# Two tiles for the bf16 parts of Q and K, the maxima's transposes in the score banks, and hand-written bodies two and three

## The chip, the cores and the metric
The kernel runs on one core of one Trainium2 chip. The metric is the device time of a launch in microseconds: 1466.98 us, the median of three runs (1466.23 to 1468.59). The profile is of a further run of 1465.31 us, of which 1463.6 us are the span of the core.

## The reference, cut to what matters
Two layers over 32 sequences of 256 tokens with 256 channels; each sequence has a context of 77 tokens.

```python
# layer 0: 16 heads of 16 channels
q, k, v = split(x @ w_attn + b_attn)                       # self attention, causal
w  = softmax(where(causal, q @ k.T / 4, -1e5))
ck, cv = split(ctx @ w_attn[:, 256:] + b_attn[256:])       # cross attention, padding mask
cw = softmax(q @ ck.T / 4 + mask * -1e5)
a  = 0.5 * ((w @ v) @ w_oproj + (cw @ cv) @ w_oproj) + b_oproj
n  = layernorm(x + a)
h  = layernorm(n + gelu(n @ w_fc + b_fc) @ w_mproj + b_mproj)
# layer 1: one head, keys and values are the context
X   = h + softmax(h @ ctx.T / 16) @ ctx
out = relu(X @ W1.T + b1) @ W2.T + b2 + X
```

## The kernel before
**Pipeline of six ages.** The program is written out in full: 38 bodies, and body i works on up to seven sequences at once. Sequence i is projected (age 0), sequence i-1 has its row scores computed for the maxima (age 1), sequence i-2 its numerators and products (age 2), i-3 output projection, first norm and the MLP (3), i-4 second norm and the scores of layer 1 (4), i-5 the rest of layer 1 (5), i-6 is stored (6). In each body every engine runs a list of steps in an order written by hand, `do(age, step, index)`. It is the same list in every body; steps whose sequence does not exist are left out. So the first bodies are thin: body 0 only projects sequence 0, body 1 adds its row scores, body 2 its numerators and products.

**Q and K.** `project` leaves Q and K in PSUM (L438). ScalarE rounds them to bf16 (high part, L757), VectorE takes the rest (L960), ScalarE rounds that (middle, L763), and GpSimd takes the lowest part (L1185). All three parts lie in one tile `qk_p`. From it SP's DMAs (`spread`, L289) copy ten pieces into `stack[s.par]`: three for the middle part, five for the high one, two for the low one, 16 partitions each. A scores matmul contracts over the 98 or 102 rows of this stack. The stack exists twice, by the parity of the sequence; `qk_p` exists once, so that `project_high` of the next sequence waits for the high pieces of the one before (`stack_hi`), `project_mid` for the middle ones, `project_low` for the low ones.

**Maxima.** `row_scores` fills 18 banks a sequence (L488, L494, L500). For 12 of them VectorE adds the causal mask in PSUM (`mask_rows`, L987), then takes the row maxima (`row_max`, L1006). After the last, `max_transposes` turns the maxima on TensorE into row 0 of `o_bank` (L509), ScalarE and VectorE split them in two (L785, L1012), and SP copies them into the stack (`max_rows`, L285). Only then may `numerators` of that sequence start (L525), in the next body. `products` (L558) needs GpSimd's `split` (L1201), and each quad of heads must wait until VectorE's `norm` (L1019, L1026) has emptied `o_bank` of the quad before.

**Banks.** Row scores and numerators take turns in banks 0 to 2, by the table TURNS; other uses share banks 3 to 5. `take` makes TensorE wait for the reader of the last use of a bank.

**Start.** SP first issues the loads of inputs and of some weights, then the mask's way through DRAM. After the stack copies of sequence 0 follow eight rows of ones for both stacks and 14 weight loads (`constant_rows`, `other_weights`).

Of the kernel before, what the change touches and what calls it, by code (L numbers as in the profile page):

```python
# [58 lines left out]
N_SCORE = 3  # L59

# [7 lines left out]
        ("num", 16, 2), ("num", 18, 2), ("row", 9, 1), ("row", 12, 1), ("row", 15, 1)),  # L68
# [4 lines left out]
    "o": (("pv", 0, 2), ("pv", 1, 2), ("pv", 2, 2), ("pv", 3, 2), ("max", 0, 1)),  # L73
# [19 lines left out]
def build(nc, x, xcT, ctx_t, ctxT, mask, w_qk, b_qk, w_v, b_v, w_o, b_o, w_fc, b_fc, w_m, b_m,  # L93
          g1r, g1, be1r, be1, g2, be2, w1T, b1, w2T, b2, out):
    ctx = ExitStack()
    with ctx:
# [25 lines left out]
        causal = sb("causal", [P, 4, P], BF16)  # L122
        half_pow = sb("half_pow", [P, TB])
# [14 lines left out]
        qk_p = sb("qk_p", [P, 3, GROUPS, COLS], BF16)  # L138
# [61 lines left out]
        stack_hi, stack_mid, stack_low = sem("stack_hi"), sem("stack_mid"), sem("stack_low")  # L200
# [30 lines left out]
        def run(eng, body, before):  # L231


            def python_body(i):
                if i in before:
                    before[i]()
                body(lambda age: Seq(i - age, (i - age) // 2, (i - age) % 2, age) if 0 <= i - age < B else None)

            for i in range(B + DEPTH):
                python_body(i)  # L240
# [25 lines left out]
        def _(sp):  # L266
# [20 lines left out]
            def spread(s, part_, places, done):  # L287
                for slot, lo, hi in places:
                    sp.dma_start(stack[s.par][slot * HD:(slot + 1) * HD, :, lo:hi],  # L289
                                 qk_p[:, part_, :, lo:hi]).then_inc(done, 16)  # L290

            def stack_high(s):
                wait(sp, t_ready, T_BANKS * (s.n - 1))
                if s.n == 0:
                    sp.wait_ge(dve_clear, 1)
                    sp.wait_ge(pool_clear, 1)
                if s.n == 1:
# [3 lines left out]
                             ).then_inc(stack_hi, 16)  # L301
                sp.wait_ge(qk_hi, 4 * (s.n + 1))
                spread(s, 0, PLACES[0], stack_hi)

            def stack_middle(s):
                wait(sp, t_ready, T_BANKS * (s.n - 1))
                sp.wait_ge(qk_mid, s.n + 1)
                spread(s, 1, PLACES[1], stack_mid)

            def stack_lowest(s):  # L310
                wait(sp, t_ready, T_BANKS * (s.n - 1))
                sp.wait_ge(qk_low, s.n + 1)
                spread(s, 2, PLACES[2], stack_low)
                if s.n == 0:
                    constant_rows()
                    other_weights()
# [15 lines left out]
            def constant_rows():  # L332
                sp.wait_ge(const_dve, N_CONST_DVE)
                sp.wait_ge(pool_clear, 3)
                for p in range(2):
                    for r in range(2):
                        for row, col, width in ((2 * r, COL_K, S), (2 * r + 1, COL_C, SE)):
                            sp.dma_start(stack[p][ROW_MAX + row:ROW_MAX + row + 1, :, col:col + width],
                                         ones[0:1, 0:width].rearrange("p (o c) -> p o c", o=1)
                                         .broadcast_to([1, H, width])).then_inc(const_dma, 16)  # L340
# [6 lines left out]
            def other_weights():  # L347
                loads = [(wfc[:, :, :], w_fc), (bfc[:, :], b_fc), (wm[:, :, :], w_m), (w1s[:, :, :], w1T), (b1s[:, :], b1),
                         (w2s[:, :, :], w2T), (b2s[:, :], b2), (g1s[:, :], g1), (be1s[:, :], be1), (g2s[:, :], g2),
                         (be2s[:, :], be2), (g1b[:, :], g1r.partition_broadcast(P)),  # L350
# [3 lines left out]
                assert len(loads) == N_LOADS  # L354
# [16 lines left out]
            run(sp, body, {0: masks_out})  # L371
# [4 lines left out]
        def _(pe):  # L376
# [38 lines left out]

            def take(s, use, idx=0):

                turns = TURNS["o" if use in ("pv", "max") else BANK_OF[use, idx]]
# [899 lines left out]
```

## Time and profile before

| | before |
|---|---|
| median of three runs | 1466.98 us |
| the profiled execution: time, span | 1465.31 us, 1463.6 us |
| TensorE busy | 1384.1 us (95%) |
| VectorE, ScalarE, GpSimd busy | 1106.3 (76%), 931.8 (64%), 1024.1 (70%) |
| mean granted TensorE clock | 0.973 of full speed |
| TensorE's clock in 40 slices of 36.6 us | 7679 in the first four, then 9, an 8 in the last |

A busy TensorE row counts overlapping, pipelined matmuls; a row of 95% says that little time passes without any matmul under way, not that the engine is at its peak. The clock has two levels, 2.4 GHz (1.00) and 1.2 GHz (0.50); a number between is a mean over a stretch. Bodies can be found in the trace by TensorE's L438 (the first step of a body) and L509 (the last).

### The profile page before, as it was taken

What the parts mean: (1) busy time and instruction counts of PE and PEld (TensorE: products, weight loads), DVE (VectorE), ACT (ScalarE), POOL (GpSimd) and SP (SyncE); (2) the same over time, 40 slices, a digit from 0 to 9 for tenths busy, and PEclk for the clock granted to TensorE, in tenths of its full rate; (3) what the DMA queues carried; (4) which work ended last, traced back from release to release, by engine and by line L of the source; (5) the groups of instructions that cost most, each with busy time, mean ns of one, the idle gap of its engine ahead of it and who ended that gap; (6) DMA issues with size and microseconds to landing.
All of it is one profiled execution on the core that took longest, in us unless ns stands there. A gap on an engine that the chain in (4) does not pass through costs nothing.

```text
span 1463.6 us, 34292 instructions
## 1 busy us (share of the span) xinstructions
PE 1384.1 (95%) x13316; PEld 1179.3 (81%) x13316; DVE 1106.3 (76%) x2574; ACT 931.8 (64%) x1857; POOL 1024.1 (70%) x561
## 2 busy tenths in 40 slices
PE   3679999999999999999999999999999999999886
PEld 2457788888888888888888888888888888887775
DVE  3577777878887787788777878887787888877641
ACT  1235766666677666667766666777666667766652
POOL 5167777777876777788677777877777778777750
PEclk7679999999999999999999999999999999999998
DMA  7964445665544566645446665544566655445000
GB/s 99 154 63 56 61 57 72 80 80 63 61 67 65 66 80 80 72 55 70 64 63 78 80 80 55 68 67 66 66 80 80 78 52 70 65 56 63 21 20 15
DMA packets 106752, 98.32 MB, mean 67 GB/s; under 512 B 10496, under 2 KB 85216, under 8 KB 106336
## 3 DMA queue, kind: packets, MB, share of 16 engines
q1 hardware_dynamic: 106592, 96.15, 52.0%
q8 instruction: 106, 1.74, 0.7%
q14 instruction: 54, 0.44, 0.2%
HBM read 28.72 MB, written 8.40 MB: 25 GB/s over the span
## 4 chain that ended last, share of the span: by engine, by line
PE 86%; DMA 5%; DVE 4%; SPq 1%; POOL 1%; issue 1%; ACT 1%; DVEq 0%; ACTq 0%; POOLq 0%
PE bank L599 15%; PE bank L611 13%; PE o_bank L558 9%; PE bank L438 7%; PE bank L525 4%; DMA stack<-mTl 4%; PE bank L460 4%; PE bank L654 4%; PE bank L664 4%; PE bank L532 4%; PE bank L488 4%; PE bank L580 3%; PE bank L566 3%; PE bank L500 3%; PE bank L464 2%; PE bank L528 2%
## 5 line engine op out<-in xcount | busy, mean ns | idle before, releaser
L1201 POOL TENSOR_TENSOR pf<-pf 128x2560 f16<-128x2560 f32 x128 | 570.5, 4457 | 6.1 <-ACT pf L802 0.6
L802 ACT ACTIVATE pf<-bank 128x512 f32<-128x512 f32 (+1 forms) x640 | 349.8, 593 | 89.5 <-PE bank L532 43.1
L1006 DVE TENSOR_REDUCE mx<-bank 128x2 f32<-128x512 f32 (+3 forms) x576 | 363.2, 650 | 19.6 <-PE bank L500 15.9
L1195 POOL TENSOR_SCALAR_AFFINE_SELECT pf<-pf 128x1024 f32<-128x1024 f32 x128 | 140.0, 1094 | 296.7 <-ACT pf L802 296.7
L599 PE MATMUL bank<-nT,wfc 128*128 128x256 f32 x1024 | 248.3, 385 | 1.1 <-DVE o_sb L1087 1.1
L611 PE MATMUL bank<-wm,hid 128*128 128x256 f32 x1024 | 245.4, 383 | 0.0
L987 DVE TENSOR_TENSOR bank<-bank,causal 128x256 f32<-128x256 f32 (+1 forms) x384 | 193.0, 518 | 65.5 <-PE bank L488 63.4
L611 PEld LDWEIGHTS bank<-wm,hid 128*128 128x128 f32 x1024 | 187.1, 190 | 25.9
L599 PEld LDWEIGHTS bank<-nT,wfc 128*128 128x128 f32 x1024 | 184.3, 190 | 21.5 <-issue 1.4
L836 ACT ACTIVATE hid<-bank,bfc 128x256 f32<-128x256 f32 x256 | 105.9, 467 | 102.1 <-PE bank L599 101.7
L558 PE MATMUL o_bank<-vp,pf 128*128 128x49 bf16 (+1 forms) x5120 | 164.0, 185 | 1.8 <-POOL pf L1201 1.8
L558 PEld LDWEIGHTS o_bank<-vp,pf 128*128 128x128 bf16 (+3 forms) x5120 | 155.3, 97 | 5.5 <-POOL pf L1201 2.9
L438 PE MATMUL bank<-xcs,wqk 128*128 128x256 f32 (+1 forms) x512 | 147.4, 422 | 5.7 <-DMA bqk<-in_b_qk 5.7
L1026 DVE TENSOR_TENSOR tmp<-o_bank,rden 128x192 f32<-128x192 f32 x512 | 147.8, 354 | 4.4
L1034 DVE TENSOR_REDUCE att<-tmp 128x128 f32<-128x768 f32 x128 | 120.4, 941 | 0.1
L438 PEld LDWEIGHTS bank<-xcs,wqk 128*128 128x128 f32 x512 | 92.6, 196 | 25.5 <-DMA bqk<-in_b_qk 5.7
L525 PE MATMUL bank<-stack 102*128 102x256 bf16 x512 | 90.0, 278 | 18.2 <-DMA stack<-mTl 15.5
L757 ACT ACTIVATE qk_p<-bank,bqk 128x256 bf16<-128x256 f32 (+1 forms) x128 | 61.4, 505 | 71.1 <-DMA stack<-qk_p 53.2
L1205 POOL TENSOR_TENSOR rstd<-ve,half_pow 128x2 f32<-128x2 f32 x64 | 44.7, 699 | 78.3 <-DVE nmu L1063 78.3
L488 PE MATMUL bank<-stack 98*128 98x256 bf16 x512 | 94.2, 276 | 4.2 <-DVE mx L1006 3.6
L960 DVE SCALAR_TENSOR_TENSOR qk_r<-bank,bqk,qk_p 128x256 f32<-128x256 f32 (+1 forms) x128 | 63.8, 520 | 44.5 <-ACT qk_p L757 44.5
L532 PE MATMUL bank<-stack 102*77 102x256 bf16 x512 | 90.2, 278 | 2.5 <-DVE mx L1006 1.7
(98 smaller groups left out, 2270.1 us busy)
## 6 DMA issues: line engine op xcount, KB each, us to landing
stack<-qk_p SPq DMA_DIRECT2D x128, 166.5 KB, 7.3
stack<-qk_p SPq DMA_DIRECT2D x64, 294.5 KB, 5.1
stack<-qk_p SPq DMA_DIRECT2D x128, 128.0 KB, 6.1
xcs<-in_xc_chan SPq DMA_DIRECT2D x32, 333.0 KB, 2.9
xt<-in_x_tok SPq DMA_DIRECT2D x32, 256.0 KB, 3.8
out<-o_sb SPq DMA_DIRECT2D x32, 256.0 KB, 4.0
ct<-in_ctx_tok SPq DMA_DIRECT2D x32, 77.0 KB
cTt<-in_ctx_chan SPq DMA_DIRECT2D x32, 77.0 KB
```

What stands on the lines that cost most here:

```text
L438: mm = nc.tensor.matmul(at("project", step)[:, e * width:(e + 1) * width], wqk[:, k, which, g, :], xcs[s.par][:, k, 0:width], start=e == 0 ...
L488: mm = nc.tensor.matmul(o[:, a, :], st[0:R, h, COL_Q + P:COL_Q + S], st[0:R, h, COL_K:COL_K + S], start=a == 0, stop=a == 1, skip_group_ch ...
L525: mm = nc.tensor.matmul(t[:, e * S:(e + 1) * S], st[0:ROWS, h, COL_K:COL_K + P], st[0:ROWS, h, COL_Q:COL_Q + S], start=first, stop=last, s ...
L532: mm = nc.tensor.matmul(t[0:SE, e * S:(e + 1) * S], st[0:ROWS, h, COL_C:COLS], st[0:ROWS, h, COL_Q:COL_Q + S], start=first, stop=last, ski ...
L558: mm = nc.tensor.matmul(ob[:, qb, u * HV:(u + 1) * HV], w, vp[s.par][0:rows, blk, QH * q + h4, :], start=first, stop=False, skip_group_che ...
L599: mm = nc.tensor.matmul(dst[:, e * S:(e + 1) * S], wfc[:, k, f * P:(f + 1) * P], nT[:, k, :], start=e == 0 and k == 0, stop=k == KC - 1, s ...
L611: mm = nc.tensor.matmul(dst[:, t * D:(t + 1) * D], hid[:, f, t * P:(t + 1) * P], wm[:, f, :], start=f == 0 and t == 0, stop=f == FC - 1, s ...
L802: nc.scalar.activation(dst, src, ACT.Exp, scale=HD ** -0.5).then_inc(t_done, 1)
L987: v.tensor_tensor(o, o, later, ALU.add).then_inc(s_masked, 1)
L1006: v.tensor_reduce(dst, src, AX_X, ALU.max, negate=True).then_inc(s_done, 1)
L1026: ins = v.tensor_tensor(tmp[:, t, :, :, e, :], src.rearrange("p h (d k) -> p h d k", k=V_PARTS), rb, ALU.mult)
L1201: g.tensor_tensor(low(pf[q][:, :]), pf[q][:, :], high(pf[q][:, :]), ALU.subtract).then_inc(pl_ready, 1)
```

## The change
**Tiles and semaphores.** `qk_p` becomes two tiles, taken by the parity of the sequence, and `stack_hi`, `stack_mid` and `stack_low` two semaphores each. **Maxima.** Their transposes go to bank 2, in the ring of the scores. In all bodies TensorE now ends with row scores 16 and 17, `up` 3, `max_transposes`, `values` 0, and VectorE takes row maximum 17 ahead of `norm` 3. **Masks.** For sequences 0 and 1 TensorE adds the causal mask by a matmul with a bf16 identity, and VectorE leaves it out. **Start.** The high pieces of sequence 0 go ahead of its middle ones, the rows of ones for stack 0 ahead of both; small weights are loaded at the start, the four big ones in body 2; the value bias on VectorE and most of GpSimd's clears come after the first projection. **Body 2** (the third) has an order of its own on TensorE and VectorE, with all products last, and **body 3** (the fourth) on VectorE and SP: SP copies the maxima of sequence 1 ahead of the stack copies of sequence 2.

```diff
-        qk_p = sb("qk_p", [P, 3, GROUPS, COLS], BF16)
+        qk_p = [sb(f"qk_p{p}", [P, 3, GROUPS, COLS], BF16) for p in range(2)]
-        stack_hi, stack_mid, stack_low = sem("stack_hi"), sem("stack_mid"), sem("stack_low")
+        stack_hi, stack_mid, stack_low = ([sem(f"stack_{n}{p}") for p in range(2)] for n in ("hi", "mid", "low"))
...
 TURNS = {
...
-        ("num", 16, 2), ("num", 18, 2), ("row", 9, 1), ("row", 12, 1), ("row", 15, 1)),
+        ("num", 16, 2), ("num", 18, 2), ("row", 9, 1), ("row", 12, 1), ("row", 15, 1), ("max", 0, 1)),
...
             def project_high(s, step):
                 if step == 0:
-                    wait(act, stack_hi, 16 * HI_LOADS * s.n)
+                    wait(act, stack_hi[s.par], 16 * HI_LOADS * s.half)
...
             def stack_middle(s):
+                if s.n == 0:
+                    high_parts(s)
...
             def stack_lowest(s):
...
                 if s.n == 0:
-                    constant_rows()
-                    other_weights()
+                    sp.wait_ge(pool_clear, 3)
+                    constant_rows(1)
+                if s.n == 1:
+                    big_weights()
...
                 sp.dma_start(mask_dram[:, :, :], mask_p[:, :, :]).then_inc(mask_out, 16)
+                small_weights()
                 sp.wait_ge(mask_out, 16)
...
+            def body_three(age):          # SP
+                do(2, max_rows)
+                do(0, load_x)
+                do(1, stack_middle)
+                do(1, stack_high)
+                do(1, stack_lowest)
+                do(3, load_context)
+                do(2, load_tokens)
...
             def row_scores(s, m):
+                    if s.n < PE_MASKS:    # PE_MASKS = 2
+                        mm = nc.tensor.matmul(o[:, :, P:S], identb[:, :], causal[:, 0:2, :], start=False, stop=True,
+                                              skip_group_check=True)
...
             def max_transposes(s):
-                    mm = nc.tensor.transpose(ob[0:MX, 0, t * P:(t + 1) * P], mx[:, t, :], ident[:, :])
+                    mm = nc.tensor.transpose(at("max", 0)[0:MX, t * P:(t + 1) * P], mx[:, t, :], ident[:, :])
...
                 do(1, row_scores, 16)
+                do(1, row_scores, 17)
                 do(3, up, 3)
-                do(1, row_scores, 17)
-                do(0, values, 0)
                 do(1, max_transposes)
+                do(0, values, 0)
...
             def mask_rows(s, m):
+                if s.n < PE_MASKS:
+                    return
...
                 do(2, row_max, 15)
                 do(2, row_max, 16)
+                do(2, row_max, 17)
                 do(3, norm, 3)
-                do(2, row_max, 17)
                 do(2, max_low)
```

SP's queue from the stack copies of sequence 1 on (`ones` are the rows of ones; `mTh` and `mTl` the maxima; each `stack<-qk_p` one or two pieces). Before, with the maxima of sequence 1 behind the high pieces of sequence 2:

```order
L274 DMA xt<-in_x_tok 128x512
L270 DMA xcs<-in_xc_chan 128x666
L289 DMA stack<-qk_p 16x8x1178
L289 DMA stack<-qk_p 16x16x256
L289 DMA stack<-qk_p 16x16x333
L299 DMA stack<-mask_scratch 2x16x77
L289 DMA stack<-qk_p 16x8x1178
L289 DMA stack<-qk_p 16x16x256 x2
L289 DMA stack<-qk_p 16x16x333 x2
L285 DMA stack<-mTh 2x16x256
L285 DMA stack<-mTl 2x16x256
```

And now, where the big weights are new in this place as well:

```order
L359 DMA wfc<-in_w_fc 128x2048
L359 DMA wm<-in_w_m 128x2048
L359 DMA w1s<-in_w1T 128x512
L359 DMA w2s<-in_w2T 128x512
L276 DMA xt<-in_x_tok 128x512
L287 DMA stack<-mTh 2x16x256 [waits mt_hi]
L287 DMA stack<-mTl 2x16x256 [waits mt_low]
L272 DMA xcs<-in_xc_chan 128x666 [waits v_ready]
L291 DMA stack<-qk_p 16x8x1178 [waits qk_mid,t_ready]
```

The maxima moved ahead of the eight pieces, and of the load of sequence 3.

TensorE at the end of body 2 (third body; the last row scores, `values` of sequence 2, the transposes of the maxima, then body 3 with its projection and the numerators of sequence 1). Before:

```order
L558 MATMUL o_bank<-vp,pf 128x49 x16
L500 MATMUL bank<-stack 128x77 x6
L558 MATMUL o_bank<-vp,pf 128x49 x24
L500 MATMUL bank<-stack 128x77 x10
L460 MATMUL bank<-wv,xcs 128x256 x4
L509 MATMUL o_bank<-ident,mx 72x128 x2
L438 MATMUL bank<-xcs,wqk 128x333 x2
L525 MATMUL bank<-stack 128x256 x4
```

And now:

```order
L520 MATMUL bank<-causal,identb 128x512
L526 MATMUL bank<-stack 128x77 x32
L535 MATMUL bank<-ident,mx 72x128 x2
L480 MATMUL bank<-wv,xcs 128x256 x4
L584 MATMUL o_bank<-vp,pf 128x49 x160
L458 MATMUL bank<-xcs,wqk 128x333 x2
L551 MATMUL bank<-stack 128x256 x4
```

All 160 matmuls of the products stand between the transposes of the maxima and the numerators that need them; the transposes stand ahead of `values`.

## Rows read from the trace of the kernel before
**Rows 1.** Windows in the steady part: engines' busy time, granted clock, DMA share.
```profile
400.00:700.00 300.00, 298.13 (x2930) 257.19 (x2929) 241.19 (x563) 204.44 (x409) 219.68 (x119) 1.00 0.56 69
```
**Rows 2.** Waits of TensorE: us in total, times, longest; last row for 400:700 alone.
```profile
PE bank L525 <- DMA stack<-mTl: 15.5, 12, 6.5
PE bank L464 <- DVE qk_r L960: 15.3, 1, 15.3
...
PE bank L525 <- DMA stack<-mTl: 1.8, 4, 0.9
```
**Rows 3.** Timeline of TensorE at the start: start, duration, line, count, [idle before].
```profile
40.14 0.58 PE L488 MATMUL bank<-stack 98*128 98x256 bf16 x2
...
63.93 0.49 PE L509 MATMUL o_bank<-ident,mx 128*72 128x128 f32 x2
...
68.42 1.04 PE L525 MATMUL bank<-stack 102*128 102x256 bf16 x4 [2.88 <-DMA stack<-mTl]
...
99.67 2.96 PE L460 MATMUL bank<-wv,xcs 128*128 128x256 f32 x8
102.47 0.38 PE L509 MATMUL o_bank<-ident,mx 128*72 128x128 f32 x2
...
110.51 1.04 PE L525 MATMUL bank<-stack 102*128 102x256 bf16 x4 [6.54 <-DMA stack<-mTl]
...
115.70 0.38 PE L488 MATMUL bank<-stack 98*128 98x256 bf16 x2
```
**Rows 4.** Timeline of SP's queue at the start: issues of stack copies and maxima.
```profile
18.19 2.00 SPq L289 DMA_DIRECT2D stack<-qk_p  x3
...
48.34 1.95 SPq L289 DMA_DIRECT2D stack<-qk_p  x3
...
65.61 0.64 SPq L285 DMA_DIRECT2D stack<-mTl  x1
...
89.86 1.88 SPq L289 DMA_DIRECT2D stack<-qk_p  x3
```
**Rows 5.** Chain that ended last: body 3's maxima, then a steady body's.
```profile
104.00 6.47 DMA stack<-mTl
...
613.73 2.76 DMA stack<-mTl
```
**Rows 6.** Timeline of VectorE, then of ScalarE, before the first stack copies.
```profile
7.72 4.50 DVE L940 MEMSET stack<- 6x5328 bf16 x1 [1.17 <-issue]
12.25 2.91 DVE L946 TENSOR_SCALAR hid<-zeros,bvs 128x128 f32<-128x128 f32 x2
...
16.91 1.19 ACT L763 ACTIVATE qk_p<-qk_r 128x1178 bf16<-128x1178 f32 x1 [4.22 <-DVE qk_r L960]
```
**Rows 7.** Windows, all engines: DMA share and GB/s are the last columns.
```profile
27.00:30.00 3.00, 0.00 (x0) 0.00 (x0) 0.00 (x0) 0.00 (x0) 0.00 (x0) 0.50 1.19 94
...
64.00:66.00 2.00, 1.54 (x7) 0.80 (x5) 0.55 (x2) 1.30 (x2) 0.00 (x0) 0.97 0.05 2
...
68.42:102.47 34.05, 29.13 (x297) 21.94 (x297) 25.48 (x57) 15.16 (x26) 27.26 (x11) 0.66 0.53 60
...
110.00:115.00 5.00, 4.49 (x20) 3.52 (x21) 0.00 (x0) 3.13 (x6) 1.58 (x2) 0.50 0.27 66
115.00:147.00 32.00, 29.63 (x339) 24.67 (x338) 27.67 (x64) 18.61 (x34) 28.02 (x14) 0.99 0.51 55
```
**Rows 8.** Windows of VectorE's L987 alone, then of TensorE's L558 alone.
```profile
40.00:62.00 22.00, 6.00 (x12) 0.66 1.08 203
...
68.00:103.00 35.00, 7.26 (x160) 7.00 (x160) 0.67 0.54 62
```
**Rows 9.** Groups by line: VectorE's norm.
```profile
L1026 DVE TENSOR_TENSOR tmp<-o_bank,rden 128x192 f32<-128x192 f32 x512 | 147.8, 354 | 4.4
```
**Rows 10.** Timeline of ScalarE at the end of a steady body.
```profile
610.46 0.84 ACT L836 ACTIVATE hid<-bank,bfc 128x256 f32<-128x256 f32 x2 [3.02 <-PE bank L599]
612.62 0.37 ACT L785 ACTIVATE mTh<-o_bank 32x256 bf16<-32x256 f32 x1 [1.32 <-PE o_bank L509]
```

More of the change, by code:

```diff
@@ L229, in build, with run @@
         block = ctx.enter_context(nc.Block())
-        def run(eng, body, before):
+        def run(eng, body, before, other):
             def python_body(i):
@@ L330, in _, with constant_rows @@
             sp.dma_start(bos[:, :], b_o.partition_broadcast(P)).then_inc(wo_in, 16)
[L332 to L340, printed above, removed]
+            def constant_rows(p):
+                for r in range(2):
+                    for row, col, width in ((2 * r, COL_K, S), (2 * r + 1, COL_C, SE)):
+                        sp.dma_start(stack[p][ROW_MAX + row:ROW_MAX + row + 1, :, col:col + width],
+                                     ones[0:1, 0:width].rearrange("p (o c) -> p o c", o=1)
+                                     .broadcast_to([1, H, width])).then_inc(const_dma, 16)
             def masks_out():
@@ L920, in body @@
                 do(0, value_high, 0)
-            run(act, body, {})
+            run(act, body, {}, {})
         @block.vector
@@ L1147, in body, with body_two, do @@
                 do(1, row_max, 14)
-            run(dve, body, {})
+            def body_two(age):
+                def do(a, step, *args):
+                    s = age(a)
+                    if s:
+                        step(s, *args)
+                do(2, row_max, 15)
+                do(2, row_max, 16)
+                do(2, row_max, 17)
+                do(2, max_low)
+                do(1, value_rest, 0)
+                do(0, project_rest, 0)
+                do(1, mask_rows, 0)
+                do(1, row_max, 0)
+                do(1, mask_rows, 1)
+                do(0, project_rest, 1)
+                do(1, row_max, 1)
+                do(1, value_rest, 1)
+                do(1, mask_rows, 2)
+                do(0, project_rest, 2)
+                do(1, row_max, 2)
+                do(1, mask_rows, 3)
+                do(1, mask_rows, 4)
+                do(1, row_max, 3)
+                do(1, row_max, 4)
+                do(1, mask_rows, 5)
+                do(1, row_max, 5)
+                do(1, mask_rows, 6)
+                do(1, row_max, 6)
+                do(1, mask_rows, 7)
+                do(1, row_max, 7)
+                do(1, mask_rows, 8)
+                do(1, row_max, 8)
+                do(1, mask_rows, 9)
+                do(1, row_max, 9)
+                do(1, mask_rows, 10)
+                do(1, mask_rows, 11)
+                do(1, row_max, 10)
+                do(1, row_max, 11)
+                do(1, row_max, 12)
+                do(1, row_max, 13)
+                do(1, row_max, 14)
+                do(1, row_max, 15)
+                do(1, row_max, 16)
+                do(1, row_max, 17)
+                do(1, max_low)
+                do(2, norm, 0)
+                do(2, add_parts, 0)
+                do(2, norm, 1)
+                do(2, add_parts, 1)
+                do(2, norm, 2)
+                do(2, add_parts, 2)
@@ L1151, in _ @@
+            run(dve, body, {}, {2: body_two, 3: body_three})
         @block.gpsimd
@@ L1251, in body @@
                 do(4, shift, 1)
-            run(pool, body, {})
+            run(pool, body, {}, {})
 N_LOADS = 14
 N_CONST_DMA = 2 * 4
-N_CONST_POOL = 4
+N_CONST_POOL = 6
 N_CONST_DVE = 7
```

236 lines of the change are left out of this document (177 added, 59 removed).

## The prediction
> **What bounds the kernel now.** I read the windows of the steady part first, then the waits of TensorE, then the timeline of the first bodies on each engine. In the steady part TensorE is under way for 298.1 of 300 us at the full clock, and the next engine, VectorE, for 241.2 [rows 1]. There the kernel is TensorE's list of matmuls, and an edit that only frees ScalarE, VectorE or SP is worth nothing. What TensorE waits for lies elsewhere: of its waits for the DMA that brings the maxima, 15.5 us in 12 pieces, 1.8 us fall into those 300 us, and one single wait of 15.3 us for VectorE lies in the start [rows 2]. The reader is to see that the first 116 us hold nearly all there is to win. I name their marks by TensorE's timeline [rows 3]:
> - A, the first row scores of sequence 0: 40.14
> - T1, the transposes of its maxima: 63.93; N1, its first numerators: 68.42
> - T2, the transposes for sequence 1: 102.47; N2, its first numerators: 110.51
> - C, the first row scores of sequence 2: 115.70.
>
> From C on body 3 has its full list, and what C gains the end gains, unless a later body gives it back.
>
> **The stack copies have a price of their own.** By the code a sequence's ten pieces hold 1767 KB (1.81 MB). While they run, the core moves 94 GB/s at a full DMA share [rows 7], so 19.2 us, and with some 2 us of landing (a copy of the maxima by itself takes 2.76 from its issue, its last issue step included [rows 5]) about 21 us from the first issue until all has landed. A range of 19 to 22.5 is what I allow. Row scores need all ten pieces.
>
> The row shows 94 GB/s. The Trainium skill (SBUF — State Buffer, "Door 1: The DMA port swizzle") says that the bandwidth depends on how many ports a transfer's partitions reach, and gives 104 GB/s for 16 partitions; two transfers are not fused. By it each copy would take 17.4 us and C would come 1.8 us earlier; the trace is near it and a tenth slower, and I stay with the trace. It speaks against the change in one point: a second tile doesn't make the copies faster.
>
> **A, from 40.14 to about 36.** Before, SP issues the first copy at 18.19 [rows 4], since VectorE does the value bias (2.91 us from 12.25 on) between its memset, which ends at 12.22, and the rest of the projection, after which ScalarE rounds the middle part from 16.91 [rows 6]. Then the high pieces go, ScalarE's `project_high` of sequence 1 waits for them in the single tile, and VectorE and TensorE's `values` behind it: the wait of 15.3 us. Now the high pieces go first. They need only the memset (12.25). Four rows of ones and the mask's row stand ahead of them, five issues at about 0.6 us (a copy's issue is 2.00/3 = 0.67 [rows 4]), so the first copy issues at 15.3. Middle and low parts are ready by then plus 3 us, in time. All landed: 15.3 + 20.7 = 36.0, and nothing else holds A. Gain 4.1; bounds 2.7 (22 us for the copies) and 5.8 (19). The ten small weight loads, some 5 us of issues, end at about 11.5, before the memset does; moved weights cost nothing.
>
> **T1.** From A to T1 were 23.8 us. VectorE was the limit, and its 12 mask additions cost 6.00 us [rows 8]. Two row-score matmuls take 0.58 us at the low clock [rows 3], so a mask matmul is about 0.3, twelve 3.5; most of it lies beside VectorE, and I charge 1. Before, `values` (99.67 to 102.47 in body 2, so 2.8 us, and somewhat more at the low clock) stood between last scores and transposes and covered VectorE's last maxima; now it is behind, and about 1.5 us of VectorE's tail is open instead, which gives back 2. So 23.8 - 6.0 + 1 - 2 = 17: T1 = 53. Bounds 15.5 and 20.
>
> **N1.** Two things compete. On TensorE: from T1 to N1 were 4.49 us with a wait of 2.88 [rows 3], so 1.6 of work, to which `values` now comes with 2.8 to 3.6: 57.5 to 58.3. On the queue: the eight copies of sequence 1 were issued 8.2 us after A (48.34 against 40.14 [rows 4]), as they wait for its projection; now at 44. Their 1508 KB take 15.8 us, as the fall of the DMA share to 0.05 at 64 shows [rows 7]: to 60. The maxima are issued at T1 + 1.7 (65.61 against 63.93) = 54.7, behind them, and land about 2 us after them. N1 = 62; gain 6.4, bounds 5 and 8.
>
> **T2.** From N1 to T2 were 34.05 us, with TensorE under way for 29.13 [rows 7]. Out of this go the products, 7.26 us [rows 8], and `values`, 2.8; in come 12 mask matmuls, at most 3.5. That leaves 29.1 - 7.3 - 2.8 + 3.5 = 22.5, were there no waits and the clock as before (mean 0.66). VectorE, 25.48 us in the old stretch, loses 6.0 of masks and some 7 of norms and sums: 12.5, nearly all of it behind the first row scores, which come about 5 us after N1 as in body 3 (115.70 against 110.51). VectorE thus can't be done before N1 + 18. I take 22 (range 18, with the full clock, to 26): T2 = 84.
>
> **N2 and C.** After T2, TensorE has `values`, four quads of products with three norms between them that can't be overlapped (4 x 0.354 = 1.4 and a reciprocal [rows 9]), the projection. Transposes and projection are 8.04 - 6.54 = 1.5 [rows 3]: 1.5 + 2.8 + 7.3 + 3 x 1.7 = 16.7, and less at the full clock. N2 = T2 + 13 to 17: the old wait of 6.54 us [rows 3] goes, filled with work, and the copy of the maxima meets no queue. But the copies of sequence 2, issued at 89.86 before [rows 4], 12.6 us ahead of T2, now stand behind the maxima: T2 + 2.6, behind a load of 341 KB (1.7 at the 203 GB/s of a stretch with weight loads [rows 8]). They land at T2 + 2.6 + 1.7 + 20.7 = T2 + 25. TensorE would be at C 5.2 after N2, at T2 + 18 to 22. So a new wait of 3 to 7 us appears, before row scores 0 in body 3, as the successor of the one of 6.54: C = 84 + 25 = 109. Gain 6.7, with bounds 3 and 12.
>
> **The clock.** Before, the clock was at 0.50 for about 5 us after the idle stretch ahead of N2, and full from 115 on [rows 7]. Now the idle stretch lies ahead of C, so the first 5 us after it run at half, which is work of 2.5 us more. Part of this falls on times in which TensorE would wait for VectorE anyway. I charge 1.5 us (0 to 2.5).
>
> **Steady bodies.** The transposes come ahead of `values`, which is 2.8 us at a clock of 0.66, so 1.8 at the full one. ScalarE however now does two gelus (0.84 us) between `up` 3 and the maxima's rounding [rows 10], so the copy is issued 1 us earlier. Beside the two waits of the start (2.88 and 6.54) the waits for it sum to 15.5 - 9.4 = 6.1 us. A copy 1 us earlier covers most waits up to 0.9, the longest in rows 2's 300 us; I take 4 of the 6.1. The bounds are 0 and 6. The second tile takes a wait from ScalarE, which is not the limit: nothing. Bank 2 waits for `max_low` only for numerator bank 2, behind numerators that need the same maxima: nothing. `up` 3 and row scores 17 change places: nothing.
>
> **Sum**, against the profiled execution: 1465.3 - 6.7 (C) + 1.5 (clock) - 4 (steady waits) = 1456.1. The median of the runs shown lies 1.7 us above that execution: 1457.8. Half of the clock's charge and a little of VectorE's waits in body 3 may be relieved by numerators that run ahead there, and I round down to 1457.
>
> **The rivals.**
> - *The stack copies of sequence 2 eat the start.* If body 2 stays at the low clock and ScalarE paces its exponentials, T2 = N1 + 26, copies 22.5, and C lies at 62 + 26 + 27 = 115: gain 1, all lost to the clock. What stays are 3 us of the steady waits: 1464. For it: the mean clock of 0.66 in that stretch; against it: TensorE will wait less there.
> - *A dense body 2.* With few waits TensorE reaches the full clock 5 us after N1 and stays there, as it does from 115 on although VectorE makes it wait now and then. T2 = N1 + 18, copies 19.5, C = 62 + 18 + 24 = 104, a gain of 11.7, less 1.5 and 4 steady: 1452.5.
> - *The maxima come later in the steady bodies.* Their copy lands close to the time at which TensorE wants it: four waits in 300 us, of 0.9 us at most [rows 2]. Were ScalarE's two gelus, or VectorE's last maxima, to delay them by 0.7 us against before, each of 28 bodies would pay 0.5: 14 us, less 5 from the start: 1476. It decides at 1.8 us, by which the transposes come earlier; the gelus take 0.84 of it. Against it: VectorE's row maximum 17 no longer waits for the norm.
> - *No gain in the steady part*, as the waits there have other causes: 1461. A corner of the forecast.
>
> **How the numbers follow.** The forecast with its corner 0.62 (own range 1453 to 1461.5), the eaten start 0.16, the dense body 0.16, late maxima 0.06. A measurement of this kernel can tell about 0.2% (2.9 us) from no change, so faster is below 1464.0. From the first and third case nearly all, from the second half: faster 0.83. Same 0.11, slower 0.06 with what the late maxima and unnamed causes hold. The range takes in both neighbours: 1450.5 to 1465.
>
> **What would show it.** In the profile after: A at 35 to 37, and the wait of 15.3 us for VectorE gone, with one for the stack copies in its place; no L987 equivalent in bodies 1 and 2; N1 at 62; in body 3 no long wait for the maxima, but one of 4 to 8 us for the stack copies ahead of the row scores; C near 109; then bodies as long as before, with fewer waits for the maxima. I am wrong if C is later than 114, if a steady body is over 0.2 us longer than one before, or if the copies take other than 19 to 22.5 us.

## The result, and the profile after

The changed kernel takes 1514.6 us (median of 4 runs, 1507.08 to 1516.07), the one before 1466.73 (4 runs on the same chip, 1466.23 to 1468.59). The ratio is 1.0314, 95% interval 1.0278 to 1.0349: 48 us slower. I had forecast 1457 with a range of 1450.5 to 1465. The time is far outside it, on the other side.

The page of the changed kernel: its span, the shares of the chain that ended last (by engine, then by line), and one group of matmuls (busy us, mean ns).

```profile
span 1512.5 us, 34315 instructions
...
PE 77%; DMA 13%; DVE 3%; SPq 2%; ACT 2%; issue 2%; POOL 1%; DVEq 0%; ACTq 0%; POOLq 0%
PE bank L625 15%; PE bank L637 12%; DMA stack<-mTl 11%; PE o_bank L584 8%; PE bank L458 6%; PE bank L551 4%; PE bank L680 4%; PE bank L690 4%; PE bank L558 4%; PE bank L508 4%; PE bank L606 3%; PE bank L592 3%; PE bank L526 2%; PE bank L517 2%; DMA stack<-qk_p 2%; PE bank L554 2%
...
L637 PE MATMUL bank<-wm,hid 128*128 128x256 f32 x1024 | 255.9, 395 | 0.0
```

The page of before has these for the shares and the group.

```profile
PE 86%; DMA 5%; DVE 4%; SPq 1%; POOL 1%; issue 1%; ACT 1%; DVEq 0%; ACTq 0%; POOLq 0%
...
L611 PE MATMUL bank<-wm,hid 128*128 128x256 f32 x1024 | 245.4, 383 | 0.0
```

The span grew by 48.9 us (from 1463.6), and the DMA's share of the chain from 5% to 13%; the copy of the maxima alone holds 11%. Here is what TensorE waits for in the changed kernel (total, times, longest), then the same windows as in [rows 1].

```profile
PE bank L551 <- DMA stack<-mTl: 49.5, 31, 6.4
PE bank L508 <- DMA stack<-qk_p: 20.4, 2, 16.4
...
400.00:700.00 300.00, 290.10 (x2843) 250.49 (x2842) 234.01 (x549) 198.73 (x397) 214.25 (x118) 0.99 0.53 69
```

Against [rows 2], the wait for VectorE of 15.3 us has gone and a wait for the stack copies has come; that was forecast. But the wait for the maxima went from 15.5 us in 12 pieces to 49.5 in 31: nearly every body now has one. And TensorE is under way for 290.1 of 300 us where it was for 298.1 [rows 1]. The loss is in the steady bodies.

**Where the 48.9 us are.** Take TensorE's timeline at the start, which answers [rows 3].

```profile
37.11 0.58 PE L508 MATMUL bank<-stack 98*128 98x256 bf16 x2 [16.45 <-DMA stack<-qk_p]
...
56.07 0.63 PE L535 MATMUL bank<-ident,mx 128*72 128x128 f32 x2 [1.16 <-DVE mx L1096]
...
67.42 1.04 PE L551 MATMUL bank<-stack 102*128 102x256 bf16 x4 [6.41 <-DMA stack<-mTl]
...
90.78 0.64 PE L535 MATMUL bank<-ident,mx 128*72 128x128 f32 x2 [1.16 <-DVE mx L1096]
...
107.58 0.60 PE L551 MATMUL bank<-stack 102*128 102x256 bf16 x4
...
115.19 0.58 PE L508 MATMUL bank<-stack 98*128 98x256 bf16 x2 [3.95 <-DMA stack<-qk_p]
...
148.00 0.38 PE L535 MATMUL bank<-ident,mx 128*72 128x128 f32 x2
...
155.76 1.03 PE L551 MATMUL bank<-stack 102*128 102x256 bf16 x4 [2.81 <-DMA stack<-mTl]
```

And the last two marks in the kernel before.

```profile
147.49 0.38 PE L509 MATMUL o_bank<-ident,mx 128*72 128x128 f32 x2
...
152.23 0.61 PE L525 MATMUL bank<-stack 102*128 102x256 bf16 x4 [1.51 <-DMA stack<-mTl]
```

In the marks of the prediction: A 37.11, T1 56.07, N1 67.42, T2 90.78, N2 107.58, C 115.19. T2 lies 11.7 us ahead of before, yet C only 0.5, and T3 (the transposes for sequence 2) 0.5 behind. So the start gives nothing, and the account of the loss is:

- the start up to T3: 148.00 - 147.49 = 0.5
- the numerators of body 4: 2.81 - 1.51 = 1.3 more waiting
- the maxima from body 5 on: 49.5 - 6.41 - 2.81 = 40.3 us of waits against 15.5 - 2.88 - 6.54 - 1.51 = 4.6, so 35.7 more
- the clock: the group L637 runs right behind these numerators and takes 255.9 us where it took 245.4 (L611). That is 10.5 us at an unchanged count of 1024.

The sum is 48.0, of 48.9. The clock's part is seen in windows of the changed kernel (granted clock third from the right) around one of the longer waits:

```profile
284.00:288.00 4.00, 1.98 (x10) 1.39 (x8) 1.39 (x3) 0.03 (x1) 0.00 (x0) 1.00 0.65 103
288.00:290.00 2.00, 1.63 (x6) 1.32 (x7) 0.00 (x0) 0.94 (x1) 0.00 (x0) 0.56 1.01 262
290.00:292.00 2.00, 2.00 (x7) 1.62 (x6) 0.00 (x0) 1.42 (x3) 0.00 (x0) 0.59 0.11 41
292.00:294.00 2.00, 2.00 (x18) 1.67 (x17) 1.59 (x5) 1.37 (x3) 0.77 (x1) 1.00 0.00 0
```

TensorE is idle for half of 284 to 288 (its numerators at 288.37 waited 2.38 us for the maxima), and then the clock is near its lower level, 1.2 GHz, for 4 us. From 160 to 1300 us there are five such dips (at 288, 636, 726, 814 and 1076) and the end of a sixth at 160; two more follow at 1380 and 1428 (granted clock 0.57 in 1380:1384 and in 1428:1432). Before is at the full clock in all of these places. Read in windows of 2 us, each full one loses 1.6 to 1.7 us of work at the full clock.

**Why the maxima are late.** SP's queue in one steady body of before, then the piece of the chain that ended last and TensorE's numerators:

```profile
597.54 1.87 SPq L289 DMA_DIRECT2D stack<-qk_p  x3
...
599.99 5.11 SPq L289 DMA_DIRECT2D stack<-qk_p  x5
...
613.73 0.65 SPq L285 DMA_DIRECT2D stack<-mTl  x1
614.49 1.28 SPq L289 DMA_DIRECT2D stack<-qk_p  x2
...
616.54 0.61 PE L525 MATMUL bank<-stack 102*128 102x256 bf16 x4 [0.24 <-DMA stack<-mTl]
```

The same of the changed kernel, with ScalarE's last gelus ahead of its rounding of the maxima:

```profile
661.00 1.88 SPq L291 DMA_DIRECT2D stack<-qk_p  x3
...
663.45 3.22 SPq L291 DMA_DIRECT2D stack<-qk_p  x5
...
674.06 0.84 ACT L921 ACTIVATE hid<-bank,bfc 128x256 f32<-128x256 f32 x2 [3.16 <-PE bank L625]
...
675.89 0.66 SPq L287 DMA_DIRECT2D stack<-mTl  x1
676.65 2.23 SPq L291 DMA_DIRECT2D stack<-qk_p  x2
...
675.89 5.17 DMA stack<-mTl
...
681.10 0.61 PE L551 MATMUL bank<-stack 102*128 102x256 bf16 x4 [1.41 <-DMA stack<-mTl]
```

Count from the first stack copy. Before, the copy of the maxima is issued at +16.19 and takes 2.76 us from there [rows 5]: it lands at +19.0. After, it is issued at +14.89, 1.3 us earlier, as I had forecast (1 us). But it takes 5.17 us and lands at +20.1. An earlier issue is a later landing.

What differs is the queue that it meets. A window of before, then one of after, at the moment of issue (DMA share and GB/s are last):

```profile
613.00:614.00 1.00, 1.00 (x6) 0.76 (x5) 0.97 (x2) 0.93 (x1) 0.00 (x0) 1.00 0.31 22
```

```profile
675.00:676.00 1.00, 1.00 (x6) 0.90 (x5) 0.82 (x2) 0.15 (x1) 0.00 (x0) 1.00 1.20 85
```

Before, the eight high and middle pieces are nearly through when the copy is issued (a share of 0.31). After, the DMA engines are still full with them (1.20), and the two low pieces (SP's x2) are issued 0.76 us behind the maxima, while the earlier ones still drain. The theory for the experiments: *the copy of the maxima, issued into full queues with the low pieces right behind, lands with these; issued when the queues have almost run empty it lands 2.8 us later and ahead of them.* One rival is that the new order of the bodies' end costs by itself, on TensorE or VectorE. Another is that the start, or the two tiles, set something that the steady bodies keep.

### The profile page after: what moved, and what is told of

Its sections match the earlier page's. It is cut to its first block, busy times and chain, and to the rows that moved or that the text cites. A ratio compares the mean times of both kernels' runs of the same rounds, so it can differ in the third digit from the quotient of the medians.

```text
span 1512.5 us, 34315 instructions
## 1 busy us (share of the span) xinstructions
PE 1397.0 (92%) x13340; PEld 1189.1 (79%) x13340; DVE 1093.2 (72%) x2550; ACT 933.1 (62%) x1857; POOL 1025.2 (68%) x563
## 4 chain that ended last, share of the span: by engine, by line
PE 77%; DMA 13%; DVE 3%; SPq 2%; ACT 2%; issue 2%; POOL 1%; DVEq 0%; ACTq 0%; POOLq 0%
PE bank L625 15%; PE bank L637 12%; DMA stack<-mTl 11%; PE o_bank L584 8%; PE bank L458 6%; PE bank L551 4%; PE bank L680 4%; PE bank L690 4%; PE bank L558 4%; PE bank L508 4%; PE bank L606 3%; PE bank L592 3%; PE bank L526 2%; PE bank L517 2%; DMA stack<-qk_p 2%; PE bank L554 2%
## 5 line engine op out<-in xcount | busy, mean ns | idle before, releaser
L637 PE MATMUL bank<-wm,hid 128*128 128x256 f32 x1024 | 255.9, 395 | 0.0
L1077 DVE TENSOR_TENSOR bank<-bank,causal 128x256 f32<-128x256 f32 x360 | 181.0, 518 | 56.2 <-PE bank L508 54.8
L637 PEld LDWEIGHTS bank<-wm,hid 128*128 128x128 f32 x1024 | 194.2, 197 | 28.6
L458 PE MATMUL bank<-xcs,wqk 128*128 128x256 f32 (+1 forms) x512 | 150.9, 430 | 6.4 <-DMA bqk<-in_b_qk 6.4
L551 PE MATMUL bank<-stack 102*128 102x256 bf16 x512 | 90.8, 280 | 50.6 <-DMA stack<-mTl 49.5
L458 PEld LDWEIGHTS bank<-xcs,wqk 128*128 128x128 f32 x512 | 97.3, 200 | 28.8 <-DMA bqk<-in_b_qk 6.4
L551 PEld LDWEIGHTS bank<-stack 102*128 102x128 bf16 x512 | 47.9, 100 | 78.9 <-DMA stack<-mTl 62.0
L1141 DVE TENSOR_TENSOR y<-bank,nb 128x512 f32<-128x512 f32 x32 | 22.1, 692 | 107.6 <-PE bank L637 107.6
## 6 DMA issues: line engine op xcount, KB each, us to landing
stack<-qk_p SPq DMA_DIRECT2D x128, 166.5 KB, 7.3
```

The costliest lines, as they stand in the source:

```text
L458: mm = nc.tensor.matmul(at("project", step)[:, e * width:(e + 1) * width], wqk[:, k, which, g, :], xcs[s.par][:, k, 0:width], start=e == 0 ...
L551: mm = nc.tensor.matmul(t[:, e * S:(e + 1) * S], st[0:ROWS, h, COL_K:COL_K + P], st[0:ROWS, h, COL_Q:COL_Q + S], start=first, stop=last, s ...
L637: mm = nc.tensor.matmul(dst[:, t * D:(t + 1) * D], hid[:, f, t * P:(t + 1) * P], wm[:, f, :], start=f == 0 and t == 0, stop=f == FC - 1, s ...
L1077: v.tensor_tensor(o, o, later, ALU.add).then_inc(s_masked, 1)
```

## The experiments

All ratios are against the kernel before, on the same chip, with 95% intervals. e1 to e4 ran together, then e5 to e8, then e9 and e10.

**e2: the new end of the bodies alone.** The kernel before, with nothing of the change but this (bank 2 for the transposes, and VectorE's row maximum 17 ahead of norm 3, too):

```diff
+                do(1, row_scores, 17)
                 do(3, up, 3)
-                do(1, row_scores, 17)
+                do(1, max_transposes)
                 do(0, values, 0)
-                do(1, max_transposes)
```

> The kernel before, with one part of the change alone: maxima's transposes in bank 2, the new order at the end of every body on TensorE (row scores 17, up 3, transposes, values) and row maximum 17 ahead of norm 3. Theory (the end order makes the maxima's copy early, and early is late): the steady bodies are 1.2 us longer as in the changed kernel, 1505 to 1515. Rival (the second tile or the bodies with an own order are to blame): 1463 to 1469.

It took 1514.89 us, ratio 1.0339 (1.0314 to 1.0363). This one edit has the whole loss. Its trace is that of the changed kernel: TensorE's wait, and one landing in the chain that ended last.

```profile
PE bank L525 <- DMA stack<-mTl: 46.9, 31, 4.2
...
625.32 5.93 DMA stack<-mTl
```

**e3: all but the new end.** The changed kernel, with TensorE's old end of the common bodies.

```diff
+                do(3, up, 3)
                 do(1, row_scores, 17)
-                do(3, up, 3)
+                do(0, values, 0)
                 do(1, max_transposes)
-                do(0, values, 0)
```

> The changed kernel with TensorE's old order at the end of the common bodies (up 3, row scores 17, values, transposes); all else as changed. Theory (end order): the steady loss goes, waits for the maxima under 15 us, 1462 to 1468, what is left of the start's changes. Rival (second tile): stays at 1505 to 1515.

1473.67 us, ratio 1.0052 (1.0032 to 1.0072). 41 us come back, with the waits for the maxima down to 17.7 in 16 pieces and L637 back at a mean of 383 ns. So e2 and e3 agree on the place from both sides. e3 keeps the transposes in bank 2 and VectorE's row maximum 17 ahead of `norm` 3, so these two do not cause the loss; it comes with TensorE's order. The level was a miss: I had expected it to be as fast as before or faster, and it is some 8 us slower. Something in the start costs as well; e5 to e8 look for it.

**e4: two tiles alone.** The kernel before with a tile for each parity and semaphores for each.

```diff
-        qk_p = sb("qk_p", [P, 3, GROUPS, COLS], BF16)
+        qk_p = [sb(f"qk_p{p}", [P, 3, GROUPS, COLS], BF16) for p in range(2)]
```

> The kernel before with the two tiles and their semaphores alone. Theory (end order): no change, 1464 to 1469, since only ScalarE loses a wait. Rival (second tile): without the wait for the high pieces ScalarE and others crowd the DMA or its queue; 1490 to 1515.

1465.09 us, ratio 1.0 (0.9988 to 1.0011): nothing. The wait of 15.3 us for VectorE [rows 2] shrinks to 5.7 and one of 12.5 for the stack copies takes its place:

```profile
PE bank L488 <- DMA stack<-qk_p: 12.5, 1, 12.5
...
PE bank L464 <- DVE qk_r L960: 5.7, 1, 5.7
```

**e1: the low pieces wait for the landing of the maxima.** The changed kernel, with this in SP's common body between `max_rows` and `stack_lowest`:

```diff
+            def max_landed(s):
+                sp.wait_ge(max_in[s.par], 32 * (s.half + 1))
...
                 do(2, max_rows)
+                do(2, max_landed)
                 do(1, stack_lowest)
```

> The changed kernel, with SP waiting in every body but body 3 until the maxima have landed before it issues the two low pieces behind them. Theory (shared landing): a copy of the maxima that is issued while the high pieces still fill the queues lands together with the low pieces issued right behind it, 3 us later than it could; then now it lands some 18.3 us after the first stack copy instead of 20 to 21, TensorE's waits for the maxima fall from 49.5 us to under 15 and the time to about 1480, if the low pieces, now 3 to 4 us later, do not make row scores 0 wait; where they do, each body gives back 1 us and the time is 1500. Rival (queue position): the copy lands late because it stands behind the full queues whatever follows it; then the waits for the maxima stay at 45 to 50 us and the time at 1510 or more.

1492.52 us, ratio 1.0177 (1.0156 to 1.0198), so 22 us faster than the changed kernel, between the two times that I had expected. The waits for the maxima fell from 49.5 to 7.8. But now the row scores wait: 44.4 less the start's 17.1 is 27.3 us in 25 pieces. One of these, 3.72 us at C, is a wait that the changed kernel has too; the others, 1.0 us each, are for the low pieces. TensorE's two waits, then SP's queue, the chain and TensorE in one steady body:

```profile
PE bank L512 <- DMA stack<-qk_p: 44.4, 26, 17.1
PE bank L555 <- DMA stack<-mTl: 7.8, 12, 2.7
...
649.68 1.88 SPq L294 DMA_DIRECT2D stack<-qk_p  x3
...
664.55 0.66 SPq L287 DMA_DIRECT2D stack<-mTl  x1
668.38 1.60 SPq L294 DMA_DIRECT2D stack<-qk_p  x2
...
664.55 3.81 DMA stack<-mTl
...
669.38 4.46 DMA stack<-qk_p
...
674.09 0.38 PE L512 MATMUL bank<-stack 98*128 98x256 bf16 x2 [0.91 <-DMA stack<-qk_p]
```

Issued at the same +14.9 and with nothing behind, the copy lands at +18.7 instead of +20.1. It still takes 3.8 us: it goes through only when the high pieces are through. So issuing it 1.3 us earlier wins 0.3 here, and the low pieces directly behind it cost 1.4. One reservation: SP issues in order, so the wait holds back everything behind the low pieces as well. In the changed kernel's body above, two context loads were issued at 679.72 and 680.11, still ahead of the numerators at 681.10. The 1.4 us are the price of the low pieces and these loads together.

**e10: the same wait in the kernel before.**

> The kernel before with SP waiting in every body for the landing of the maxima before it issues the low pieces. Theory (the low pieces have no slack either: they are wanted 4.6 us after the maxima): the waits for the maxima shrink from 15.5 us to about 8, mostly at the start, and in most bodies a new wait of about 1 us for the low pieces appears ahead of the row scores; 1480 to 1495. Rival (the new end's earlier maxima made the low pieces late in that experiment, not the wait of SP): 1462 to 1468.

1501.92 us, ratio 1.0239 (1.0212 to 1.0267), more than the 1480 to 1495 that I had expected; the waits for the maxima fell to 9.9 us. One body's chain and its row scores, and the waits:

```profile
PE bank L492 <- DMA stack<-qk_p: 33.8, 30, 2.4
...
623.77 2.56 DMA stack<-mTl
...
627.01 4.84 DMA stack<-qk_p
...
632.09 0.38 PE L492 MATMUL bank<-stack 98*128 98x256 bf16 x2 [0.96 <-DMA stack<-qk_p]
```

The low pieces have no slack either, even in the kernel before. Pushing them back by some 2 us costs 1.1 us in nearly every body. So what e1 still loses doesn't come from the changed kernel's start or its order, but from SP's added wait.

**e9: the new end, with the copy put back.** e2, where SP issues the maxima only when the values of the same body are there, as the old order had it of itself.

```diff
+                if s.n + 1 < B:
+                    sp.wait_ge(v_ready, 2 * s.n + 3)
                 for r, (src, done) in enumerate(((mTh, mt_hi), (mTl, mt_low))):
```

> The kernel before with the new end order (the kernel of 1514.9 us), and SP waiting for TensorE's values of the same body before it issues the two copies of the maxima: nothing moves on TensorE, the issue alone is put back by some 1 us, to about where it was before. Theory (an issue into queues that still hold the high pieces is what costs): the copy lands within 3 us of its issue again, TensorE's waits for it fall from 46.9 us to under 20, and the time to 1466 to 1480. Rival (the order of TensorE's and ScalarE's steps costs by itself): the copy comes still later, 1510 to 1530.

1474.49 us, ratio 1.0062 (1.0042 to 1.0082). A kernel that only issues a copy *later* (and with it the low pieces, which SP issues behind it) is 40 us faster than e2. This decides it against the rival: no work moved on TensorE, VectorE or ScalarE between the two. TensorE's waits for the maxima, 25.2 us, are above the 20 that I had expected. TensorE's wait, one body in which the copy is still slow, and SP's queue in the next one, in which nothing waits:

```profile
PE bank L527 <- DMA stack<-mTl: 25.2, 25, 2.8
...
614.24 4.46 DMA stack<-mTl
...
642.08 3.10 SPq L291 DMA_DIRECT2D stack<-qk_p  x3
...
657.79 0.64 SPq L287 DMA_DIRECT2D stack<-mTl  x1
```

The issue lies at +15.71, between the +14.9 of e2 and the +16.19 of before, and so do the waits: 46.9, 25.2, 15.5. It is not all or nothing; at +15.7 some copies take 3.2 us and some over 5. The steady bodies of the six traces, from 160 us on, put together from SP's and TensorE's timelines (28 bodies each; median issue of `mTl` after the first stack copy; the numerators, where they waited for it, after that issue, and their median after the first stack copy):

```
kernel               issued   numerators after the issue   after the first copy   waited
before               +16.19   2.6 to 3.5                   +19.1                   8 of 28
e9 (put back)        +15.71   3.2 to 5.8                   +19.2                  21 of 28
after                +14.88   4.3 to 6.2                   +20.0                  28 of 28
e2 (new end)         +14.88   4.2 to 6.2                   +19.9                  27 of 28
e1 (low held back)   +14.88   3.5 to 4.2                   +19.0                   9 of 28
e10 (before, held)   +16.19   2.6 to 2.8                   +18.9                   3 of 28
```

The numerators show the landing only where they waited for it. The traces also keep the moment at which each DMA engine reports its share of a copy at the copy's semaphore; the last report is the landing. Medians of the same bodies, counted from the first stack copy:

```
kernel               issued   last high piece landed   maxima landed   last low piece landed
before               +16.19   +17.5                    +18.8           +22.5
e10 (before, held)   +16.19   +17.5                    +18.7           +24.3
e9 (put back)        +15.71   +17.7                    +19.1           +22.0
after                +14.88   +17.9                    +20.0           +22.2
e2 (new end)         +14.88   +18.0                    +19.8           +22.3
e1 (low held back)   +14.88   +17.6                    +18.5           +24.0
```

This says more than the theory did, and corrects it. In all 28 bodies of each trace the maxima land behind the last high piece: the earlier issue has at most 0.2 us to win (e1 against e10). The low pieces directly behind cost the early copy 1.4 us (after against e1) and the late one nothing (before against e10). And the maxima do not land together with the low pieces; these come 2.2 us later.

**e5 to e8: what the start's own orders cost.** All four are e3 (the old end) with one to three things more. e5 drops the own orders of the third and fourth body:

```diff
-            run(sp, body, {0: masks_out}, {3: body_three})
+            run(sp, body, {0: masks_out}, {})
...
-            run(pe, body, {}, {2: body_two})
+            run(pe, body, {}, {})
...
-            run(dve, body, {}, {2: body_two, 3: body_three})
+            run(dve, body, {}, {})
```

> The changed kernel with the old end order, and without the own orders of bodies 2 and 3 (every body has the common one). Theory (the own orders only trade the wait for the maxima for one for the stack copies, and the low clock behind it): without them the copies of sequence 2 start at about 86, the numerators of sequence 1 at 106, first row scores of sequence 2 at 112 in place of 115.5, no long idle stretch ahead of them; 1467 to 1470. Rival (the own orders earn what they cost): 1473 to 1477.

e6 is e5 with SP waiting once, ahead of the low pieces of sequence 1, until the maxima of sequence 0 have landed. SP issues in order, so the four big weight loads and the load of x that follow these pieces are held as well:

```diff
+                if s.n == 1:
+                    sp.wait_ge(max_in[0], 32)
                 sp.wait_ge(qk_low, s.n + 1)
```

> As the one before, and in body 2 alone SP waits for the landing of the maxima of sequence 0 before it issues the low pieces of sequence 1. Theory (shared landing): first numerators of sequence 0 at 64.5 in place of 67.2, first row scores of sequence 1 at 70, time 2 to 3 us under the one before, 1464 to 1467. Rival (queue position): no change against it.

e7 is e6 with `PE_MASKS = 0`, so VectorE adds the masks of the first two sequences as before:

> As the one before, with all causal masks on VectorE again. Theory (VectorE limits the row scores of the thin bodies): the transposes of sequence 0's maxima come 6 us later, at about 61 to 62, the numerators at 66, and body 2 loses some us more; 3 to 8 us slower than the one before. Rival (the landing of the copies sets these bodies, whoever adds the masks): within 1.5 us of it.

e8 is e3, own orders kept, with e6's wait:

> The changed kernel with the old end order and the same wait of SP in body 2, own orders of bodies 2 and 3 kept. Theory (shared landing): first numerators at 64.5, everything up to the first row scores of sequence 2 2.5 to 3 us earlier than with the own orders alone (115.5), 1470 to 1472. Rival (queue position): 1473 to 1475.

```
kernel   median    ratio (interval)           T1      N1      T2      C       T3
before   1466.06   1                          63.93   68.42   102.47  115.70  147.49
e3       1473.67   1.0052 (1.0032 to 1.0072)  56.55   67.13   90.42   115.48  149.72
e5       1464.75   0.9987 (0.9976 to 0.9997)  56.66   67.71   101.15  109.17  143.54
e6       1463.88   0.9979 (0.9967 to 0.9990)  57.83   64.11   96.72   109.35  141.13
e7       1463.87   0.9985 (0.9974 to 0.9995)  60.90   65.17   101.97  112.05  145.50
e8       1469.62   1.0020 (1.0009 to 1.0031)  57.92   64.39   88.17   113.09  146.28
```

(The median of before is that of the runs beside e5 to e8; its marks, and those of all the others, are from the profiled executions.) e5 and e6 are the same kernel up to T1 and differ there by 1.2 us, so at these marks a difference of that size between two single executions tells nothing. What follows:

- e5 comes out faster than the 1467 to 1470 that I had expected. The own orders cost, e3 against e5, 8.9 us, and e8 against e6, 5.7. They bring T2 forward by 8.6 to 10.7 us, but they issue the copies of sequence 2 only behind the maxima of sequence 1 (93.4 in e3, 86.8 in e5). These need the queue for 20 us, so C comes 6.3 us later (115.48 against 109.17). That the transposes are early helps nobody.
- Holding SP back once, ahead of the two low pieces and of the four big weight loads that follow them in this body, moves N1 from 67.71 to 64.11 (e5 to e6). The first stack copy's issue in e5, then in e6, and TensorE's row in e6:

```profile
46.66 1.94 SPq L291 DMA_DIRECT2D stack<-qk_p  x3
```

```profile
45.57 1.96 SPq L291 DMA_DIRECT2D stack<-qk_p  x3
...
64.11 0.61 PE L553 MATMUL bank<-stack 102*128 102x256 bf16 x4 [4.77 <-DMA stack<-mTl]
```

  Of the 3.6 us, 1.1 were there before the hold acts: counted from the first stack copy, N1 is at +21.05 in e5 and at +18.54 in e6, so the hold brings 2.5. The start's first maxima had the same illness as the steady ones, but how much of it the low pieces cause and how much the big weights behind them, no run separates. Over the kernel, e6 and e5 are 0.9 us apart, within their spread, where I had expected 2 to 3. With the own orders the hold brings 4.1 us (e8's 1469.62, just below the 1470 to 1472 that I had expected, against e3's 1473.67).
- TensorE's masks bring 1 to 5 us at the marks (e6 against e7) and nothing at the end: 1463.88 and 1463.87. I had expected 3 to 8 us, and missed.
- e6 and e7 are the fastest of all, 2.2 us below before, at the limit of what can be told. The lead of e6 in the profiled executions is 6.4 us at T3 and 3.9 in the span (1459.7 against 1463.6). What takes back the difference wasn't found.

## Why the prediction was wrong, step by step

- **A, forecast 36, measured 37.11.** Right in kind: the first copy was issued at 15.86 and not at 15.3, and the copies took 21.3 us.
- **T1, forecast 53, measured 56.07.** From A it took 19.0 us, where I had 17 with bounds 15.5 and 20. The masks give less than I charged: e7 has T1 3.1 us later than e6 (4.2 later than e5), where I had counted 6.0 - 1 = 5. The new end was to give back 2; e3, with the old end, has T1 only 0.5 later, no more than chance.
- **N1, forecast 62, measured 67.42: failed.** The first stack copy of sequence 1 was issued at 46.43 and not at 44: 2.4 of the 5.4 us. The other 3.0 are the landing. I had the maxima landing 2 us after the *high and middle* pieces, at 18 us after the first stack copy; they took 21.0. With SP held back behind the maxima, in e1, e6 and e8, it is 18.5 to 18.7, near the forecast. So the missing term is what SP issues right behind the maxima (57.89, then 58.58), some 2.5 us: the two low pieces and, from 59.90 on, the four big weights. The prediction put the first at nothing without a word, and the second by "moved weights cost nothing". [rows 5] had a copy of maxima that took 6.47 us from its issue at 104.00; the sum used the 2.76 alone. (The forecast's "1508 KB" for the eight pieces are 1472.5 KB or 1.508 MB.)
- **T2 = N1 + 22, measured N1 + 23.4. C = T2 + 25, measured T2 + 24.4.** Both near, with the new wait of 3.95 us in the forecast 3 to 7. C itself (109 forecast, 115.19 measured) misses 6.2, of which 5.4 are N1's. The clock in body 3, charged at 1.5 us: from C to T3 are 32.8 us, before 31.8. The 1.0 leaves room for the charge but does not measure it, since the same stretch takes between 31.8 us (e6) and 34.4 us (e5) in the experiments.
- **The copies of sequence 2.** I took their late issue as the price of an early T2 and never worked out C with the old order of issue. e5 does it: C at 109.17, my forecast value, with none of the own orders, so the gain forecast for the start was to be had without them.
- **Steady bodies, forecast 4 us of gain with bounds 0 and 6, measured 46 us of loss** (35.7 of waits and 10.5 of clock). This step is the error. Its premises were right: the issue came 1.3 us earlier, and the old waits were 6.1 us. The link between them was not: I wrote "the copy is issued 1 us earlier" and "A copy 1 us earlier covers most waits up to 0.9". That takes the time from issue to landing as a constant, 2.76, though this row had been taken in an almost drained queue. It became 5.17. In the same rows stood 6.47 for a loaded one. A lower bound of 0 excluded a loss without a reason; a fuller queue at the new moment would have been the reason for one, with up to 6.47 - 2.76 = 3.7 us a body as its price.
- **The rival "the maxima come later in the steady bodies"** had the right place and side and the wrong cause. It had the gelus or VectorE delaying the issue; the issue came early. Its 0.5 us a body is a third of what a body lost (46 / 28 = 1.6), and its chance of 0.06 was far too low.
- **The clock** was charged for the start alone. That waits of 2 us in steady bodies can bring it down was in none of my cases; it is 10.5 of the 48 us.
- **The two tiles, bank 2, row maximum 17: nothing.** e4 confirms the tiles. The other two stand in e3 and e5, whose steady bodies do not have the loss; e5 holds all three and takes 0.9987 of the time before.

Does a rule of the queues explain the late landing? By the landings above, the copy issued at +14.9 with the low pieces behind it lands at +20.0, without them at +18.5, and the one issued at +16.2 at +18.8. The Trainium skill (DMA: Bandwidth & Descriptors, "Queues, rings and completion order") says that each engine takes its descriptors in ring order, and that a completion lands only after every *earlier* write of that engine. The traces agree with both: a small copy behind the high pieces lands behind them, in 28 of 28 bodies. This order fits the +18.5. The 1.4 us more in the changed kernel come from what is issued *behind* the copy, and do not follow from it. Part of them, 0.3 us, falls on the high pieces already, which land at +17.9 instead of +17.6. Why pieces that come later hold back earlier copies stays open; the runs show that they do, not how.

In the changed kernel and in e2 the time from issue to numerators varies from 4.2 to 6.2 us, from one body to the next, at the same +14.88. The last high piece lands between +17.3 and +18.9 in the changed kernel, and the maxima follow it, between +19.1 and +21.0. What moves the high pieces was not found.

## What to carry to other kernels

The time of a small copy from issue to landing is a property of the queue that it meets, not of the copy. Before moving an issue earlier, look up in the trace what the queue holds at the *new* moment and what is issued directly behind; if a large transfer is still draining, the earlier issue wins little, and another right behind it can turn the gain into a loss. And when the trace holds two durations for the same copy (2.76 and 6.47 here), find out which of the two cases the change brings about before taking either.

## What the runs showed of the hardware that I had not expected

- From the issue of the maxima to the numerators that waited for them were 2.6 to 3.5 us when the DMA engines had almost run empty (a share of 0.31), and 4.3 to 6.2 when the copy was issued 1.3 us sooner, into a share of 1.2 (9.5 at the start: issued at 57.89, landed at 67.4).
- Two copies of 128 and 166.5 KB, issued *behind* it with some loads after them, cost it 1.4 us when the earlier pieces were still draining (landing at +20.0 against +18.5), and nothing when these were nearly through (+18.8 against +18.7).
- With TensorE otherwise dense, waits of 1.6 to 2.4 us were followed by some 4 us near half the clock in five bodies of the changed kernel (2.38 us at 288, above), and one of 2.81 at 155.76 stands at the sixth dip. Others of that size were not: one of 2.27 us at 548.85 and one of 2.08 at 989.0 left the clock full. In the kernel before, with nothing over 0.9 us in [rows 2]'s 300 us, it never fell from 160 to 1300.
